# Edge preparation of a graph layer with another order of transfers, chunk reads and clears

### What does this kernel compute?

```python
def gnn(x, edge_index, W_l, b_l, W_r, gamma, beta):      # x already layer-normed, 6250 x 256
    src, dst = edge_index                                # 200000 edges, sorted by dst
    msg_sum = segment_sum(x[src], dst, n)
    deg = segment_sum(ones, dst, n)
    f = (msg_sum / maximum(deg, 1)[:, None]) @ W_l.T + b_l + x @ W_r.T
    f = gelu(f)
    return layernorm(f) * gamma + beta + x

x = x + gnn(_layernorm(x), (src, dst), ...)
x = x + ffn(_layernorm(x), ...)    # top-1 of 8 experts, 256 -> 1024 -> 256, capacity 1.25 N / 8
```

### What was edited?

The order of the sync queue's program, of GpSimd's and of VectorE's is changed, and ScalarE normalises a group just before it projects it. The rows of starts are spread after group 2 and no longer before group 1. Five of the eight code stores stay ahead of the groups and three follow group 1. The constants of the chunks are made first and have a semaphore of their own. The chunk reads go in two runs of nine, behind groups 3 and 4 in place of all 18 ahead of group 3. GpSimd adds the bias to `res_stage` before that to `rows`. The chunk rows are turned before the last group's sum, the check of the edge order runs later, and the clear of the sums is cut into seven copies between ScalarE's first seven copies of counts.

```diff
 @@ sync queue
             load_x(0)
-            sp.wait_ge(room_set, 1)
-            ... room_table, chunk_table rows
             sp.wait_ge(last_set, 1)
             ... next_first; load_x(1)
             sp.wait_ge(firsts_made, 1)
             ... first_table
-            for g in range(2, 4): load_x(g)
-            ... room, chunk_base, chunk_turn
+            load_x(2)
             sp.wait_ge(firsts_stored, 16)
             ... firsts_wide
+            sp.wait_ge(chunk_set, 1)
+            ... chunk_table rows
             sp.wait_ge(codes_made, 1)
-            for g in range(4, 6): load_x(g)
+            for g in range(3, 6): load_x(g)
             ... last x tile
-            for k in range(SHIFTS): ... code_table store
-            ... range_table, start_table, load_table, start_row, next_start
-            sp.wait_ge(chunk_row_made, len(RUNS) + 1)
-            ... chunk_table[2], chunk_in
+            store_codes(0)
+            ... room_table, chunk_base, chunk_turn, room
+            for k in range(1, 5): store_codes(k)
+            store_xn(0); store_res(0); store_rows(0); store_xn(1); store_res(1)
+            sp.wait_ge(starts_found, 2)
+            ... load_table, start_table
+            store_rows(1)
+            ... start_row, next_start
+            for k in range(5, SHIFTS): store_codes(k)
+            ... range_table
-            store_xn(0)
-            for g, (t0, nt) in enumerate(GROUPS):
-                store_xn(g + 1); rows_table store; res_table stores
+            for g in range(2, len(GROUPS)):
+                store_xn(g)
+                store_res(g)
+                if g == SPREAD_GROUP:                      # 2
+                    sp.wait_ge(chunk_row_made, len(RUNS) + 1)
+                    ... chunk_table[2], chunk_in
+                store_rows(g)
 @@ GpSimd
+            (base_row and turn_row first, then chunk_set; ident; room_row; the other constants)
             for g, (t0, nt) in enumerate(GROUPS):
-                if g == 3: (wait code_stored, chunk_ix_made) all PER reads
-                rows += beta
                 res_stage += b_l (two halves)
+                rows += beta
+                if g in CHUNK_READS:                       # {3: first 9, 4: last 9}
+                    (wait code_stored, chunk_ix_made) for k in CHUNK_READS[g]: read
 @@ TensorE
-            pe.wait_ge(pool_consts, POOL_CONSTS)
+            pe.wait_ge(pool_consts, IDENT_MADE)            # 3 of 10
 @@ ScalarE
             for g, (t0, nt) in enumerate(GROUPS):
-                if g == 1: spread_starts()
-                if g + 1 < len(GROUPS): normalize(g + 1)
+                if g > 0: normalize(g)
                 ... copies of the projection
+                if g == SPREAD_GROUP: spread_starts()      # also waits for ranges_found
 ...
+                    if t == 0 and q < CLEARS:              # 7, inside take_counts
+                        lo, hi = (k * (NT + 1) // CLEARS * CNT for k in (q, q + 1))
+                        nc.scalar.copy(sums_flat[:, lo:hi], fill...).then_inc(sums_cleared, 1)
-            nc.scalar.copy(sums_flat[:, :], fill...).then_inc(sums_cleared, 1)
 @@ VectorE
-            (check of the edge order and ranges, right after codes_made)
-            dve.wait_ge(pool_consts, POOL_CONSTS)
+            stats(0)
+            dve.wait_ge(pool_consts, THRESHOLDS_MADE)      # 2 of 10
             ... thresholds
-            stats(0)
             ... rows of edges found
             stats(1)
+            add_xn(0); stats(2); add_xn(1)
             ... starts found
-            add_xn(0)
+            stats(3)
+            check_order()
-            for g in range(1, len(GROUPS)):
-                stats(g + 1); add_xn(g)
-                if g == 2: chunk_indices()
-            chunk_rows()
+            for g in range(2, len(GROUPS)):
+                if g + 1 == len(GROUPS): chunk_rows()
+                add_xn(g)
+                if g == SPREAD_GROUP + 1: chunk_indices()
+                if g + 2 < len(GROUPS): stats(g + 2)
```

More of the change, by code:

```diff
@@ L442, in gnn_moe @@
                              "firsts_in", "rows_found", "row_edges_in"))
-        room_set, room_stored, room_in, chunk_stored, chunk_const_in, chunk_row_made, chunk_in_in, chunk_ix_made, chunk_edges_in, by_row_made, chunks_ps, chunks_sb, last_set, starts_found, starts_stored, loads_stored, next_start_in, starts_ready, ranges_found, ranges_stored = (sem(s) for s in (
-            "room_set", "room_stored", "room_in", "chunk_stored", "chunk_const_in", "chunk_row_made", "chunk_in_in",
+        room_set, chunk_set, room_stored, room_in, chunk_stored, chunk_const_in, chunk_row_made, chunk_in_in, chunk_ix_made, chunk_edges_in, by_row_made, chunks_ps, chunks_sb, last_set, starts_found, starts_stored, loads_stored, next_start_in, starts_ready, ranges_found, ranges_stored = (sem(s) for s in (
+            "room_set", "chunk_set", "room_stored", "room_in", "chunk_stored", "chunk_const_in", "chunk_row_made", "chunk_in_in",
                              "chunk_ix_made", "chunk_edges_in", "by_row_made", "chunks_ps", "chunks_sb", "last_set", "starts_found", "starts_stored", "loads_stored", "next_start_in", "starts_ready", "ranges_found", "ranges_stored"))
@@ L498, in gnn_moe @@
         CONSTS = 5 * 16
-        POOL_CONSTS = 10
+        SPREAD_GROUP = 2
+        CLEARS = 7
+        CHUNK_READS = {3: range(0, PER // 2), 4: range(PER // 2, PER)}
+        POOL_CONSTS, IDENT_MADE, THRESHOLDS_MADE = 10, 3, 2
         block = ctx.enter_context(nc.Block())
@@ L513, in _ @@
             load_x(0)
-            sp.wait_ge(room_set, 1)
-            sp.dma_start(room_table.rearrange("(a n) -> a n", a=1), room_row).then_inc(room_stored, 16)
-            for k, row in enumerate((base_row, turn_row)):
-                sp.dma_start(chunk_table[k:k + 1, :], row).then_inc(chunk_stored, 16)
             sp.wait_ge(last_set, 1)
@@ L522, in _, with store_codes @@
             sp.dma_start(first_table.rearrange("(p n) -> p n", p=EP), firsts[:, :]).then_inc(firsts_stored, 16)
-            for g in range(2, 4):
-                load_x(g)
-            sp.wait_ge(room_stored, 16)
-            sp.dma_start(room[:, :], room_table.rearrange("(p r) -> p r", p=P)).then_inc(room_in, 16)
+            load_x(2)
+            sp.wait_ge(firsts_stored, 16)
+            sp.dma_start(firsts_wide, first_table.rearrange("(a n) -> a n", a=1).to_broadcast([P, EDGE_ROWS])
+                         ).then_inc(firsts_in, 16)
+            sp.wait_ge(chunk_set, 1)
+            for k, row in enumerate((base_row, turn_row)):
+                sp.dma_start(chunk_table[k:k + 1, :], row).then_inc(chunk_stored, 16)
+            sp.wait_ge(codes_made, 1)
+            for g in range(3, 6):
+                load_x(g)
+            sp.wait_ge(tail_cleared, 1)
+            sp.dma_start(rows[0:LAST, NT - 1, 0:D], x[(NT - 1) * P:N, :]).then_inc(x_in[6], 16)
+            def store_codes(k):
+                at = (k * COPY_ROWS + 1) * P - k * ALIGN
+                sp.dma_start(code_table.rearrange("r n -> (r n)")[at:at + E].rearrange("(p n) -> p n", p=EP),
+                             code_i.bitcast(I32)).then_inc(code_stored, 16)
+            store_codes(0)
+            sp.wait_ge(room_set, 1)
+            sp.dma_start(room_table.rearrange("(a n) -> a n", a=1), room_row).then_inc(room_stored, 16)
             sp.wait_ge(chunk_stored, 32)
@@ L529, in _ @@
                 sp.dma_start(at, chunk_table[k, :].rearrange("(p k) -> p k", p=P)).then_inc(chunk_const_in, 16)
[L530 to L552, removed]
-            sp.wait_ge(chunk_row_made, len(RUNS) + 1)
-            sp.dma_start(chunk_table[2:3, :], chunk_row).then_inc(chunk_stored, 16)
-            sp.wait_ge(chunk_stored, 48)
-            sp.dma_start(chunk_in, chunk_table[2, :].rearrange("(p k) -> p k", p=P)).then_inc(chunk_in_in, 16)
+            sp.wait_ge(room_stored, 16)
+            sp.dma_start(room[:, :], room_table.rearrange("(p r) -> p r", p=P)).then_inc(room_in, 16)
+            for k in range(1, 5):
+                store_codes(k)
             start = [sp.alloc_register("sp_start")]
@@ L577, in store_xn, with store_res @@
                     sp.dma_start(xn_table[t0 * P:N, :], pieces[0:LAST, t0, 0:2 * D]).then_inc(xn_stored, 16)
-            store_xn(0)
-            for g, (t0, nt) in enumerate(GROUPS):
[L581 to L584, removed]
+            def store_res(g):
+                t0, nt = GROUPS[g]
                 for b, h0 in enumerate(range(0, nt, HALF)):
@@ L588, in _, with store_rows @@
                     sp.dma_start(res_table[:, t0 + h0:t0 + h0 + n, :], res_stage[:, b, 0:n, :]).then_inc(res_spilled[b], 16)
-                if g == 2:
+            def store_rows(g):
+                t0, nt = GROUPS[g]
+                sp.wait_ge(r_biased, t0 + nt)
+                sp.dma_start(rows_table[:, t0:t0 + nt, :], rows[:, t0:t0 + nt, 0:D]).then_inc(rows_spilled, 16)
+            store_xn(0)
+            store_res(0)
+            store_rows(0)
```

(96 more changed lines are left out.)

### Where does the old version spend its time?

The page is one execution under the profiler, slowest core; times in us unless marked ns, Lnnn a source line. Parts: engine busy times, 40 slices in busy tenths (PEclk is TensorE's granted clock), DMA queues, the critical chain, the costliest instruction groups (busy, mean ns, idle before and its releaser), DMA issues.

```text
span 1547.6 us, 23753 instructions
## 1 busy us (share of the span) xinstructions
PE 1270.2 (82%) x8529; PEld 1015.5 (66%) x8529; DVE 984.4 (64%) x2304; ACT 486.7 (31%) x1047; POOL 751.1 (49%) x658
## 2 busy tenths in 40 slices
PE   0126465899599999999899989982999999999995
PEld 0015344699489988888788878872567567657754
DVE  3786269999477776766766448785156357346436
ACT  0334452233133333333333355551321321231220
POOL 8243878788777887877777001444021012112112
PEclk9967679999899999999999997775999999999998
DMA  4636459322333323333333095233021230230200
GB/s 124 215 116 228 143 163 264 101 87 86 97 91 91 91 86 92 90 97 93 89 97 92 12 353 174 82 108 96 1 77 38 88 107 14 91 103 28 95 1 9
DMA packets 100161, 159.00 MB, mean 103 GB/s; under 512 B 19821, under 2 KB 77287, under 8 KB 99665
## 3 DMA queue, kind: packets, MB, share of 16 engines
q1 hardware_dynamic: 71492, 88.02, 17.0%
q0 software_dynamic: 27088, 68.62, 14.8%
q10 hardware_dynamic: 1472, 0.96, 0.3%
HBM read 106.26 MB, written 54.73 MB: 104 GB/s over the span
## 4 chain that ended last, share of the span: by engine, by line
PE 43%; POOL 29%; issue 10%; DVE 9%; SPq 4%; DMA 3%; ACT 2%; POOLq 0%; DVEq 0%; ACTq 0%
POOL gath L757 25%; PE pH L1019 14%; PE pR L1032 13%; DVE rows L1399 5%; PE pR L951 3%; SPq L540 2%; PE pT L809 2%; PE pR L828 2%; PE pG L971 2%; POOL gath L689 2%; PE pR L955 2%; PE pR L870 1%; PE pR L871 1%; DMA load_table<-starts 1%; DMA res_table<-gath 1%
## 5 line engine op out<-in xcount | busy, mean ns | idle before, releaser
L757 POOL DMA_INDIRECT gath<-xn_table,stage x422 | 501.5, 1188 | 131.5 <-issue 127.9
L870 PE MATMUL pR<-res,rows 128*128 128x257 f16 x1372 | 313.4, 273 | 0.7 <-DVE sums L1450 0.7
L871 PE MATMUL pR<-res,rows 128*128 128x256 f16 x1372 | 313.4, 272 | 0.0
L1399 DVE TENSOR_TENSOR rows<-key,rows 128x1568 f16<-128x1568 f16 (+1 forms) x275 | 265.4, 965 | 0.0
L795 POOL DMA_INDIRECT out_rows<-res,stage x64 | 71.6, 1118 | 397.5 <-DVE res L1672 349.4
L1399 DVE TENSOR_TENSOR rows<-lane,rows 128x1024 f16<-128x1024 f16 (+1 forms) x275 | 188.6, 686 | 10.0 <-PE pT L855 8.1
L1120 ACT ACTIVATE rows<-pH 128x392 f16<-128x392 f32 x223 | 101.1, 495 | 250.8 <-PE pH L855 248.1
L1120 ACT ACTIVATE rows<-pT 128x392 f16<-128x392 f32 x224 | 101.9, 498 | 185.5 <-PE pT L855 183.2
L870 PEld LDWEIGHTS pR<-res,rows 128*128 128x128 f16 x1372 | 133.3, 97 | 16.6 <-issue 1.1
L871 PEld LDWEIGHTS pR<-res,rows 128*128 128x128 f16 x1372 | 133.8, 98 | 13.9
L828 PE MATMUL pR<-sums,xT 128*128 128x256 f32 x196 | 64.0, 464 | 92.4 <-ACT xT L1092 92.4
(11 more groups left out here) (206 smaller groups left out, 1933.7 us busy)
## 6 DMA issues: line engine op xcount, KB each, us to landing
gath<-in_L_ffn_w SPq DMA_DIRECT2D x8, 1024.0 KB, 7.5
res<-in_L_ffn_w SPq DMA_DIRECT2D x8, 1024.0 KB, 7.4
slot_table<-fill SPq DMA_DIRECT2D x1, 7930.0 KB
stage<-slot_table SPq DMA_DIRECT2D x8, 910.0 KB
gath<-xn_table,stage POOLq DMA_INDIRECT x422, 3.0
code_table<-sums SPq DMA_DIRECT2D x8, 781.2 KB
rows<-in_x SPq DMA_DIRECT2D x6, 1024.0 KB, 9.7
xn_table<-res SPq DMA_DIRECT2D x6, 1024.0 KB
```

The source lines that it names most:

```text
L757: nc.gpsimd.indirect_dma_start(gath[:, (j % SLOTS) * COLS + k % COLS, 0:2 * D], None, xn_table, bass.IndirectOffsetOnAxis(ap=src_ix[:, k:k ...
L870: nc.tensor.matmul(pD[:, 0:CNT], of, pieces[:, h, D:D + CNT], start=first, stop=False)
L871: done = nc.tensor.matmul(pD[:, 0:D], of, pieces[:, h, 0:D], start=False, stop=last)
L1399: done = nc.vector.tensor_tensor(v.rearrange("p n (a b) -> p n a b", b=4), like[:, :].rearrange("p (a b) -> p a b", b=4).unsqueeze(1).to_b ...
```

### How long did it take before?

| | |
|---|---|
| time, median of 3 runs | 1543.99 us (1543.12 to 1546.56) |
| the profiled execution: its own time, and its span | 1549.32 us, 1547.6 us |
| preparation, 0 to 228 us: busy share of 0 to 90 / 90 to 112 / 112 to 228 us, TensorE | 14% / 0% / 55% |
| the same, DMA engines | 49% / 20% / 55% |
| segment sums, 228 to 890 us | TensorE 596 us busy of 662 |
| rest, 890 to 1548 us | TensorE 597 us busy of 658 |
| GpSimd, issue of the 422 gathers (L757) | 501.5 us busy, 131.5 us idle ahead of them, 127.9 of it "issue" |

### What was expected?

The prediction took GpSimd's unwaiting gathers to pace the kernel after the preparation, so their start moves the end. First gather near 195 instead of 219 us: 1544 - 24 = 1520 us, range 1502 to 1538 us.

### What happened to the run time?

The kernel now needs 0.7% less time.

The changed kernel takes 1533.99 us (median of 6 runs, 1531.07 to 1539.91), the kernel before 1545.48 us (1543.12 to 1547.14): ratio 0.993, 95% interval 0.9908 to 0.9952. It is faster, by 11.5 us (0.7%), where 24 us were forecast. Each kernel has one profiled execution, and its time need not be the median: the one of the changed kernel, 1539.91 us, is the slowest of its six. Differences of 2 or 3 us between traces are therefore weak.

What follows compares the result with a forecast made beforehand.

Steps and rivals of the forecast that it cites:

- the path: GpSimd's gathers, 219.4 to 849.0 us, wait for nothing, so their start moves the end; 24 us expected from it.
- the term of 10 to 20 us: Preparation, on top of groups 2 to 6: code stores, spread of starts, second nine reads and chunk rows, 10 to 20 us.
- Statistics and normalisation of group 0: Start of the preparation: both were to start some 11 us earlier.
- The code stores were to cost about 6 us each: Sync queue in the preparation: about 6 us of transfer per store, with the codes complete near 115 us.
- groups 0 and 1 get their stores away: Early preparation: their stores were to leave only near 75 to 90 us, because of the code stores.
- five groups of 16 us: Middle of the preparation: groups 2 to 6 at 16 us each, from about 90 us.
- Chunk reads were to begin near 140: Late preparation: chunk reads begin near 140 us instead of 154 us.
- the first gather near 195 us: End of the preparation on GpSimd: first gather near 195 us instead of 219 us.
- the one-hots near 196 us: End of the preparation on VectorE: one-hots start near 196 us instead of 228 us.
- The chunk rows were to take 14 us: VectorE, before the last group: turning the chunk rows takes 14 us.
- The clear in pieces: Clear of the sums, 10.9 us, cut in pieces: brings little, as VectorE paces that stretch.
- The way to the other side: Preparation: split reads and code stores make groups queue; gathers start at 225 us, time 1550 us; slower given 0.09.

### Why the prediction got the direction and overrated the gain

The forecast was 1520 us, 24 us under the kernel before; measured were 1534 us, 11.5 us under it. The direction held and the time lies in the stated range of 1502 to 1538 us, but the gain is less than half of the forecast.

The main cause of the measured outcome: the reordering ended the long wait of 14.46 us for the table of starts (1.5 us in the kernel before, once the stores ran fast), but the slow transfers that had caused it now held other work. Each of the eight code stores (125 partitions, 781 KB) moves at about 121 GB/s, with the DMA engines 31.2% busy while nothing but these stores moves. The change only moved them: five ahead of the groups, three behind group 1. ScalarE waited 17.7 us in group 1, for a result issued behind four of them, and 17.9 us behind group 2, for the last of them. With nothing else altered in the changed kernel but each code store issued as 112 and 13 partitions, 2.64 MB moved in 8 us instead of 0.97 MB, the 17.7 us became 5.4 us, the 17.9 us went, and the time fell to 1521.0 us. The same edit on the kernel before, without any of the change, gave 1528.1 us, 15.5 us less. So the slow stores cost 15.5 us before the reordering and 13.0 us after it: it moved that cost and hardly lowered it. On top of the two-part stores the whole reordering is worth 7 to 8 us (1521.0 against 1528.1 us, each kernel under its own runs of the kernel before: 23.6 against 15.5 us), so the slow stores do not hide a gain of 24 us either.

The Trainium skill, "DMA: Bandwidth & Descriptors", section "Why a DMA increments its semaphore by 16 and not by 1", states that a transfer goes to the largest number of engines up to 16 that divides the size of the slowest dimension on both of its sides; for 125 that makes 5, or 31.25% of 16, and for 112 it makes 16. By that rule, the trace agrees: 31.2% with 125 partitions and 96.5% with 112 and 13.

Two steps failed above all: the path (that the start of the gathers moves the end) and the term of 10 to 20 us for everything that stands between the groups. Step by step:

- The prediction let the start of the gathers move the end, and took 24 us from it. This failed. The first gather moved by 1.8 us, and the end by 9.7 us. With the chunk rows put behind the last group's sum, the gathers started 8.3 us earlier than in the changed kernel and the segment sums ended only 3.1 us earlier, in step with the one-hots (2.7 us). With the chunk rows moved forward in the kernel before, the gathers started 4.0 us later and the sums ended 4.5 us earlier. The prediction took GpSimd's stream for one that never waits; but its last gather moved by 9.2 us when its first moved by 1.8 us, so the stream follows the sums. Over all eight kernels the end of the segment sums moved with the one-hots within 3.1 us, and differed from the shift of the first gather by up to 8.5 us.
- Statistics and normalisation of group 0 were to start some 11 us earlier. The mechanism was right, the size too high: VectorE's statistics started at 31.5 instead of 39.7 us, ScalarE at 38.2 instead of 45.7 us.
- The code stores were to cost about 6 us each and the codes to be complete near 115 us. This term was mis-sized. The rate was right, the completion was not: the last three were issued from 104.8 us on, and the codes were complete at 129.1 us. The issue came late because group 1, whose stores stood ahead of them, was itself held by the first five. That groups 0 and 1 get their stores away only near 75 to 90 us was too early too: the last of them was issued at 103.3 us.
- 10 to 20 us were allowed on top of five groups of 16 us for code stores, the spread, the second run of reads and the chunk rows. Taken as written, 90 us plus 80 us plus 10 to 20 us gives 180 to 190 us and not 195 us, and the 11 us of reads and 14 us of chunk rows inside this term are already 25 us. The code stores alone took 17.7 and 17.9 us out of ScalarE's sequence. Of the second of these, only 4.7 us came back when ScalarE no longer waited for the codes, though the one-hots started 9.6 us earlier; a group store queued behind them then took 12.7 us to land.
- Chunk reads were to begin near 140 instead of 154 us, the first gather near 195 us, the one-hots near 196 us. The reads began at 157.8 us, 3.7 us later than before the change, the gathers at 217.6 us, the one-hots at 218.8 us. Group 2 was on time (its normalisation started at 94.6 us, against about 90 us assumed), and groups 3 to 5 followed one another at about 18 us, close to the 16 us; the 17.9 us between them were missing from the sum.
- The chunk rows were to take 14 us. They took 15.9 us, the first operation 8.8 us instead of 3.5 us while GpSimd was adding biases.
- The clear in pieces was to bring little. No run isolates it, and the trace agrees. From the start of the one-hots to the first gathered tile taken there are 66.2 us before and 66.0 us after.
- The way to the other side, groups that queue behind code stores and reads, did happen in part: group 2's lead of 40 us was 8.6 us when the one-hots started.

What set the start of the one-hots can be read from the traces. In seven of the eight kernels they start 6.7 to 6.8 us behind the end of the chunk rows. Before the change these stood behind the last group's sum and ended at 220.7 us; after it they waited for the second run of reads, which landed at 196.2 us, and ended at 212.1 us. That is the 8.6 us. What is not settled is which part of the change brings them: neither moving the chunk rows in the kernel before (1545.0 us) nor undoing the two runs of reads in the changed kernel (1535.7 us) accounts for them alone, and the earlier run of groups 0 to 2, the order of GpSimd's biases and the clear in pieces were not run alone.

### What carries over to other kernels?

Before reordering transfers around a slow one, look at the busy share of the DMA engines while it runs. Here it was three tenths with nothing but these stores under way, which pointed at their shape and not at their size, and reshaping them (125 partitions into 112 and 13) gave 15.5 us, where the whole reordering gave 11.5 us. A stream of issues whose gaps are listed as "issue" may still be paced by its consumer: compare its last issue as well as its first. And a group that gets far ahead gains little if the next in-order wait on its engine is for a transfer behind it in the same queue: of a lead of 40 us, 8.6 us were left.

### What did the runs show of the hardware?

VectorE and GpSimd slow each other for whole instructions. In the changed kernel GpSimd adds biases from 171.6 to 180.7 us (start us, us, engine, line, what):

```profile
171.61 4.64 POOL L754 TENSOR_TENSOR gath<-gath,sums 128x1024 f32<-128x1024 f32 x2
176.21 4.52 POOL L758 TENSOR_TENSOR rows<-rows,sums 128x2048 f32<-128x2048 f32 x1
180.89 2.84 POOL L764 DMA_INDIRECT sums<-code_table,stage  x1 [0.16 <-issue]
```

VectorE's addition, 2.29 us when alone, started in that stretch and ended at 182.9 us:

```profile
172.29 10.60 DVE L1308 TENSOR_TENSOR rows<-rows,gath 128x2048 f32<-128x2048 f32 x1 [7.20 <-ACT gath L1085]
182.81 2.28 DVE L1310 SCALAR_TENSOR_TENSOR res<-gath,res 128x2048 f16<-128x2048 f32 x1
```

GpSimd's next read issue then took 2.84 us instead of 0.94 us. The Trainium skill, "SBUF — State Buffer", section "SBUF: two separate sides", states that the two share a pair of ports: a GpSimd instruction, or a VectorE instruction in a two-port mode or with two inputs from SBUF, holds it for its full length while the other engine blocks. The trace agrees with blocking, and shows more: VectorE's addition lasted 8.3 us longer than alone, across three GpSimd instructions in a row. This took back much of what moving the chunk rows or the reads earlier gave: the chunk rows came to lie beside GpSimd's biases and stretched from 13.1 to 23.8 us and from 15.9 to 23.7 us.
